# Pseudo-inverse products over 64 rows instead of 38, and the second expert weights loaded later, in pairs

### What does this kernel compute?

```python
def moore_penrose_iter_pinv(x, iters=6):
    abs_x = jnp.abs(x)
    z = swapaxes(x, -1, -2) / (max(abs_x.sum(-1)) * max(abs_x.sum(-2)))   # max over all images and heads
    for _ in range(iters):
        xz = x @ z
        z = 0.25 * z @ (13.0 * I - xz @ (15.0 * I - xz @ (7.0 * I - xz)))
    return z

h = tok(x)                                   # 32 images, 37 tokens, 192 features
h = h + attn(layernorm(h))                   # attn1 @ (pinv(attn2) @ (attn3 @ v)), projected
x = layernorm(h)
...                                          # 12-head self-attention on x, then routing: top 2 of 8
for e in range(8):
    y = gelu(xm @ w1[e] + b1[e]) @ w2[e] + b2[e]
    out = out + combine[:, e:e+1] * y
```

### Which lines change?

The operands V, W and X are now written on all 128 rows (`HP`), and each product of the pseudo-inverse contracts over 64 rows, 26 of which are zero. For that, the banks that feed them are first cleared on all 128 rows by a product of zeros (`clear`). The scale's maximum is spread over 128 rows, in another bank. The eight loads of w2 are issued in four pairs: the first after the last half-steps, the others after three points of the chain, each reached by both tiles.

```diff
-HP = 64 + S
+HP = 128
...
-        ones = cst[:, C_ONE:C_ONE + R]
+        ones = cst[:, C_ONE:C_ONE + 128]
...
-        diag, fin = sb("diag", [R, 2, R]), sb("fin", [R, 3])
-        cinv = sb("cinv", [R, 1])
+        diag, fin = sb("diag", [R, 2, R]), sb("fin", [128, 3])
+        cinv = sb("cinv", [128, 1])
...
+        spread_max = bank[6]
...
             for e in range(E):
+                if e == 0:
+
+                    for s in range(OWN):
+                        sp.wait_ge(x_done[s], ITERS + 1)
+                elif e % 2 == 0:
+                    sp.wait_ge((h2_done, x2_ps, sc2_ps)[e // 2 - 1], OT)
                 sp.dma_start(w2t[:, e, :], w2[e]).then_inc(w2_in, 16)
...
+            def clear(b):
+
+                mm(b[:, 0:NP * S], idle[:, 0:128], idle[:, 0:NP * S], start=True, stop=True)
+
             pe.wait_ge(idle_ready, 1)
             for b in (0, 1, 4, 5):
-                mm(bank[b][:, 0:256], idle[:, 0:128], idle[:, :], start=True, stop=True)
+                clear(bank[b])
...
             def own_gram(s):
                 pe.wait_ge(at_sb, s + 1)
+                if s == 0:
+                    clear(emb_bank[0])
                 if s == 1:
 
                     pe.wait_ge(at_sb, OWN)
+                    clear(emb_bank[1])
...
+            pe.wait_ge(at_sb, OWN)
+            clear(inv_bank[2])
+            pe.wait_ge(sub_done, len(BATCHES))
+            clear(inv_bank[3])
             pe.wait_ge(diag_done, 2)
-            mm(sc_bank[0][0:R, 0:2 * R], ones[0:R, :], diag[:, :, :].rearrange("p a n -> p (a n)"), start=True, stop=True)\
+            mm(spread_max[:, 0:2 * R], ones[0:R, :], diag[:, :, :].rearrange("p a n -> p (a n)"), start=True, stop=True)\
...
                 for h in range(H):
-                    p, rows = h // 2, slice(h % 2 * 64, h % 2 * 64 + S)
-                    last = mm(inv_bank[s][rows, p * S:(p + 1) * S], left[rows, p, :], right[rows, p, :], start=True, stop=True)
+                    p, half, rows = h // 2, HALF_ROWS[h % 2], slice(h % 2 * 64, h % 2 * 64 + S)
+                    last = mm(inv_bank[s][rows, p * S:(p + 1) * S], left[half, p, :], right[half, p, :], start=True, stop=True)
```

More of the change, by code:

```diff
@@ L632, in chain @@
                             c = g * OR + s % PER * S
-                            last = mm(C[0][j * 32:(j + 1) * 32, c:c + S], ubd[0:HP, s, p, :], X[s][0:HP, p, :], start=True, stop=True)
+                            last = mm(C[0][j * 32:(j + 1) * 32, c:c + S], ubd[0:64 + S, s, p, :], X[s][0:64 + S, p, :], start=True, stop=True)
                     last.then_inc(nt_ps, 1)
@@ L992, in _ @@
             dve.wait_ge(spread_ps, 1)
-            st.done(VE.tensor_reduce(fin[:, 0:2], sc_bank[0][0:R, 0:2 * R].rearrange("p (a n) -> p a n", n=R), axis=AX.X, op=ALU.max))
+            st.done(VE.tensor_reduce(fin[:, 0:2], spread_max[:, 0:2 * R].rearrange("p (a n) -> p a n", n=R), axis=AX.X, op=ALU.max))
             st.wait()
```

### What did one profiled run look like?

The page is one execution under the profiler, slowest core; times in us unless marked ns, Lnnn a source line. Parts: engine busy times, 40 slices in busy tenths (PEclk is TensorE's granted clock), DMA queues, the critical chain, the costliest instruction groups (busy, mean ns, idle before and its releaser), DMA issues.

```text
span 233.8 us, 6102 instructions; the slowest of 8 cores (228.4 to 233.8 us)
## 1 busy us (share of the span) xinstructions
PE 203.0 (87%) x2624; PEld 174.6 (75%) x2624; DVE 102.5 (44%) x351; ACT 72.5 (31%) x196; POOL 48.8 (21%) x94
## 2 busy tenths in 40 slices
PE   6979999999899953599999939997989899999960
PEld 4768887889577643599999727746879799999960
DVE  0052849395938851444333252244652244433320
ACT  2005542637375120022222222213033344433310
POOL 4072423331312360134442060000120000000000
PEclk9999999999999975555555555555575999999995
DMA  6999799900000199500000000000000000000000
GB/s 124 283 300 293 163 246 300 333 17 1 0 3 0 43 276 301 199 6 3 6 3 3 3 0 3 0 0 0 0 3 1 0 3 3 1 3 3 0 1 18
DMA packets 7274, 17.21 MB, mean 74 GB/s; under 512 B 1566, under 2 KB 3152, under 8 KB 7248
## 3 DMA queue, kind: packets, MB, share of 16 engines
q1 hardware_dynamic: 7248, 16.83, 25.2%
HBM read 16.71 MB, written 0.11 MB: 72 GB/s over the span
## 4 chain that ended last, share of the span: by engine, by line
PE 78%; issue 5%; DVE 4%; DMA 4%; ACT 3%; SPq 2%; POOL 2%; DVEq 0%; ACTq 0%; POOLq 0%
PE ps L600 16%; PE ps L726 9%; PE ps L742 8%; PE ps L471 6%; PE ps L519 4%; DMA pt_oth_sb<-pat_oth 4%; PE ps L527 4%; PE ps L453 4%; PE ps L500 4%; PE ps L449 3%; PE ps L501 3%; PE ps L605 2%; PE ps L617 2%; PE ps L649 2%; PE ps L661 2%
## 5 line engine op out<-in xcount | busy, mean ns | idle before, releaser
L1134 DVE TENSOR_TENSOR ht_sb<-ht_sb,cb_sb 128x152 f32<-128x152 f32 x48 | 14.2, 317 | 23.4 <-ACT ht_sb L888 23.0
L888 ACT ACTIVATE ht_sb<-ps,b1t_sb 128x152 f32<-128x152 f32 x48 | 16.1, 384 | 22.4 <-PE ps L726 20.8
L600 PE MATMUL ps<-w_sb,v_sb 38*38 38x38 f32 x576 | 20.4, 254 | 2.5 <-issue 2.5
L726 PE MATMUL ps<-xm_sb,w1t_sb 64*128 64x152 f32 x288 | 21.7, 302 | 0.6 <-ACT cb_sb L770 0.6
L1010 DVE SCALAR_TENSOR_TENSOR w_sb<-ps,x_sb 102x228 f32<-102x228 f32 x24 | 9.5, 396 | 28.2 <-PE ps L600 26.5
L726 PEld LDWEIGHTS ps<-xm_sb,w1t_sb 64*128 64x128 f32 x288 | 19.7, 193 | 2.6 <-issue 2.6
L600 PEld LDWEIGHTS ps<-w_sb,v_sb 38*38 38x38 f32 x576 | 19.4, 173 | 3.0 <-issue 2.7
L1192 POOL TENSOR_TENSOR v_sb<-x_sb,cst_sb 102x228 f32<-102x228 f32 x24 | 14.9, 627 | 31.9 <-ACT x_sb L770 29.0
L770 ACT ACTIVATE x_sb<-ps 102x228 f32<-102x228 f32 x24 | 8.7, 361 | 39.3 <-PE ps L600 39.3
L742 PE MATMUL ps<-ht_sb,w2t_sb 128*64 128x152 f32 x288 | 20.6, 295 | 0.0
L600 PE MATMUL ps<-x_sb 38*38 38x38 f32 x576 | 20.0, 254 | 0.3 <-DVE x_sb L1005 0.3
(11 more groups left out here) (153 smaller groups left out, 305.8 us busy)
## 6 DMA issues: line engine op xcount, KB each, us to landing
w1t_sb<-w SPq DMA_DIRECT2D x8, 576.0 KB, 12.0
w2t_sb<-w SPq DMA_DIRECT2D x8, 576.0 KB, 10.7
pt_oth_sb<-pat_oth SPq DMA_DIRECT2D x8, 378.0 KB, 10.5
wqk_sb<-wqk SPq DMA_DIRECT2D x4, 192.0 KB, 8.5
wtok_sb<-w_tok SPq DMA_DIRECT2D x2, 288.0 KB, 5.2
pickt_sb<-pick SPq DMA_DIRECT2D x1, 512.0 KB
posb_sb<-pos SPq DMA_DIRECT2D x1, 288.0 KB, 6.0
btok_sb<-b_tok SPq DMA_DIRECT2D x1, 288.0 KB, 7.5
```

What stands on the lines that cost most here:

```text
L600: last = mm(inv_bank[s][rows, p * S:(p + 1) * S], left[rows, p, :], right[rows, p, :], start=True, stop=True)
L726: last = mm(h_bank[(j + i) % H_BANKS][:, 0:OWN_COLS], w1t[rows, e, f // 2, c, :], xm[rows, c, :], start=(c == 0), stop=(c == KC - 1))
L888: nc.scalar.activation(ht[:, j % RING, :], h_bank[j % H_BANKS][:, 0:OWN_COLS], ACT.Gelu, bias=b1t[:, e, f:f + 1])\
L1134: VE.tensor_tensor(ht[:, j % RING, :], ht[:, j % RING, :], cb[:, j // FC, :], ALU.mult).then_inc(hc_done, 1)
```

### What were the times without the change?

| | us |
|---|---|
| time, median of 3 runs (lowest, highest) | 234.77 (234.65, 234.84) |
| the profiled execution: its own time | 235.55 |
| the profiled execution: span of the slowest core (all cores 228.4 to 233.8) | 233.8 |
| TensorE busy, share of the span | 203.0, 87% |
| VectorE busy | 102.5, 44% |
| ScalarE busy | 72.5, 31% |
| GpSimd busy | 48.8, 21% |
| mean granted TensorE clock of the slowest core | 0.791 |

### Faster or slower?

Faster: a run takes 5.0% less time than it did.

| | before | after |
|---|---|---|
| time, median of 4 runs (lowest, highest), us | 234.71 (233.77, 234.84) | 223.03 (222.09, 223.65) |
| ratio after to before, 95% interval | | 0.950 (0.946 to 0.954) |
| the profiled execution: its own time | 235.55 | 222.09 |
| span of the slowest core in it | 233.8 | 220.3 |
| mean granted clock, median of the eight cores | 0.797 | 0.906 |

The kernel is 11.7 us faster. Further down, a time is the median of the fast executions of its run: of the two runs with cheap clears and with w2 unpaced, one execution of four was slow (one die over 1% longer at a lower clock, or over 1.5% above the fastest) and is left out. The page of the changed kernel: span, busy time by engine, then granted clock and DMA share in 40 slices of 5.5 us.

The account below looks back on a forecast made before the run. The prediction took unexplained TensorE waits and TensorE at half clock to bound the kernel: 234.8 - 9.0 (stops) - 9 (clock) + 1.5 (clears and fetch delay) = 218 us, range 211 to 228.

Parts of the forecast that it names:

- TensorE's stops of 8.98 us: In the pseudo-inverse products, two waits of 6.44 and 2.54 us; moving w2 past the chain should remove these 9 us.
- the instructions of TensorE that wait behind w2: At the start of the pseudo-inverse products, instruction fetch queued behind the loads of w2 explained the 9 us of stops.
- 64 rows hold the full clock: In the pseudo-inverse products, 64 rows on each half keep full clock, up to 10 us more gained; six chances in ten.
- the rival: In the pseudo-inverse, only the stop lowered the clock; w2 moved alone takes about 221 us; no chance given.
- products of zeros count: Zero operands raise the clock, as filler products on zeros over 128 rows did, 0.84 between 170 and 175 us.
- this term: Pseudo-inverse products at full clock: 1152 records at 25 ns, 28.8 us against 38.9 us; entered the sum as 9 us.
- The clears: Four wide clearing products of about 0.4 us, partly in waits, costing some 0.5 us.
- A fetch delay of 1 us behind the pairs: Some instruction fetch delay behind the paired loads of w2, costing about 1 us.
- the later chain would fall back to half clock: The later chain, with a TensorE stop at its start, should stay at half clock; no size given.
- The two gains: In the pseudo-inverse, 9.0 us from removed stops and 9 us from full clock.
- the 227 us: Whole kernel time if the clock falls despite the 64 rows: about 227 us.

Follow-up runs that it names:

- cheap clears: The changed kernel with its four added clears made on bfloat16 zeros, one pass instead of two of half speed; 222.65 us.
- w2 unpaced: The changed kernel with all eight loads of w2 sent together after the last half-step instead of in four pairs; 223.23 us.

### Why was the prediction right in direction and range, and 5 us too low?

- The kernel became 11.7 us faster for two reasons, and each was run by itself. TensorE no longer stops while the loads of w2 are in flight: with these loads moved behind the pseudo-inverse and nothing else, the kernel took 229.1 us against 234.7 us, 5.6 us less. And the products of the pseudo-inverse now run at the full clock: with these products over 64 rows and w2 left in its old place it took 230.0 us, 4.7 us less. Both together give 223.0 us, 1.4 us more than their sum, which the intervals of about 1 us on each do not tell from nothing.
- The prediction said that TensorE's stops of 8.98 us came from w2 in flight and would go with it. They do: with w2 moved alone they are gone from every core (of gaps over 0.6 us one is left, 0.72 us on one core). The size was off: 8.98 us was read from the slowest core of one execution, whose stops were the longest of the eight. Over the eight cores they last 5.5 to 9.0 us, median 6.85 us, and the products became 6.9 us shorter.
- That it is the instructions of TensorE that wait behind w2, as the prediction had it, was read from the traces, and no run isolates it; three readings bear it out together. At half clock with no other transfer there is no gap (1007 records in 33.63 us). At full clock with no other transfer a gap of 0.92 to 1.47 us stands after each burst of 128 records, beside one instruction packet of 16 KB to each. With w2 in flight the gap lasts 2.3 to 6.4 us, at either clock. The DMA records say more: in the kernels before and after every stop and every gap ends 1.2 to 1.6 us after an instruction packet is in, and with w2 in flight that packet begins up to 4.1 us after TensorE has stopped instead of 0.8 to 1.7 us before. The Trainium skill, "Runtime: NRT & Kernel Launch", section "Instruction fetch mechanics", says that instructions come in blocks of 16 KiB, 256 of them, and that the cost of crossing into the next is mostly hidden. The trace agrees on the block (128 records of products with their 128 weight loads); not on hidden, at 0.92 to 1.47 us a block.
- The prediction gave six chances in ten that 64 rows hold the full clock. They do: it is 1.00 through the products on every core. The prediction read the clock as 1.00 before the stop and 0.50 after it, from one window ahead of the stop and one inside it: in the kernel before it fell 0.2 to 5.0 us ahead of the stop on each of the eight cores. So the rival, that only the stop had lowered it, had the trace against it from the start. It falls with w2 moved alone: the clock fell to 0.50 without a stop, and the 38-row products ran on at 33.4 ns a record. With 64 rows and the stop left in place, it came back to 1.00 in the midst of the products. That products of zeros count was read from a window in which other work had kept TensorE busy just before (10.00 of 10.00 us); the added rows of zeros are what bears it out.
- Of this term the size failed: 1152 records at 25 ns were to take 28.8 us, and the products took 32.6 us. The 25 ns came from 46 records of the kernel before with a pause of 0.17 us between two half-steps in them; a burst without one runs at 19.8 ns. But a burst ends after 128 records for want of instructions, and burst and gap together take 3.5 to 4.0 us, 27 to 31 ns a record. So the full clock turned a wait for TensorE into one for its instructions, 7.2 to 9.0 us on each core, a term that the sum did not have. Against the products at half clock without stops (39.5 us) the rows gained 6.9 us, not the 9 us of the sum. The Trainium skill, "TensorE: Matmul & The Clock Gate", section "Back-to-back issue gap", gives about 25 ns as the least between small products issued one behind the other; the 19.8 ns here, a mean with two heads side by side on different rows, are below it.
- The clears were put at 0.5 us, "partly in waits". All lie on the chain of waits that leads to the scale's maximum, 2.13 us of them, and the products start 1.7 us later in the median of the cores. This term was mis-sized by over 1 us. With bfloat16 clears they took 0.70 us and the products started 1.2 us earlier, though the time hardly moved (222.65 us against 223.03 us).
- A fetch delay of 1 us behind the pairs did not come; even all eight transfers at once cost nothing that could be measured (223.2 us). What follows the products became 2.3 us shorter instead, a gain that the sum did not have. It goes with the clock, not with the move: from the last product of the pseudo-inverse to the end of the first projection, the slowest core took 1.8 us against 4.1 us before, 1.8 us also with the 64 rows alone, and 4.1 us with w2 moved alone. That projection now runs at full clock (0.2 us a record against 0.35 us before). That the later chain would fall back to half clock was right: it does, after TensorE's pause.
- Summed over the medians of the cores: 1.7 - 13.8 - 2.3 = -14.4 us, where the prediction had 1.5 - 9.0 - 9 = -16.5 us. The two gains came out 4.2 us short, and the unforeseen 2.3 us made up about half of that, by luck. The times differ by 11.7 us only. They are those of the slowest core, which stands 3.25 us above the median of the cores in the profile after and 2.4 us in the one before; and the profiled execution before was 0.8 us slower than the median time of its kernel, the one after 0.9 us faster. In the profile after, the slowest was core 0, whose products started at 86.0 us where the other cores' started at 83.3 to 84.5 us; its clock had dropped for a moment at 16 to 20 us (0.64), behind a wait for patches. In all six traces the core whose products start last is one whose clock fell between 13 and 16 us.
- The range of 211 to 228 us also held the 227 us that the prediction foresaw for a clock that falls. That the time lies in it says little of the mechanism; the two halves run alone say it.

### What carries over to other kernels?

When TensorE is granted half clock while its row of the profile shows it busy, look at how many rows its products contract over: here rows of zeros brought the full clock, and cost the products nothing (at half clock 128 records in 4.00 us over 38 rows, 127 over 64). When no producer explains a wait, look at what the DMA engines carry then, and move bulk transfers out of stretches that run through many short instructions. And when an engine gets faster, ask what feeds it next: here the gain of the clock was cut by the fetch of instructions.

### What did the runs show of the hardware?

- Under products over 38 of each 64 rows the clock fell from 1.00 to 0.50 with TensorE 1.73 to 2.00 of 2.00 us busy, and it stayed there for over 30 us without a gap. The same products over 64 rows, the added ones zero, kept it at 1.00 with TensorE busy for 2.81 of 4.00 us, and brought it back from 0.50 in their midst. With the cheap clears ahead of them it fell on three cores of eight, for 3.4 us.
- At full clock a stream of small products was faster than its instructions came: 128 records with their weight loads in 2.54 us, then 0.92 to 1.47 us without any, each ending 1.2 to 1.6 us after an instruction packet of 16 KB was in.
- A full set of DMA engines stopped such a stream for 2.3 to 6.4 us at a time, but not the chain's stretch of few, longer products (25 records in 8 us).
